# Third normalisation of four tiles on VectorE in place of ScalarE, and the last output sums in another order and on another engine

### What does this kernel compute?

```python
x = x + _layernorm(_L0_attn_ref(_layernorm(x), w_qkv, w_out))
x = x + _layernorm(_L0_ffn_ref(_layernorm(x), W_r, W_k, W_v, mu_r, mu_k))
# ffn:
x_prev = shift x by one position
xr = mu_r * x + (1.0 - mu_r) * x_prev
xk = mu_k * x + (1.0 - mu_k) * x_prev
r = sigmoid(xr @ W_r.T)
out = r * (square(relu(xk @ W_k.T)) @ W_v.T)
```

### What does the change do?

VectorE normalises the tiles i = 5 to 8 (with subtract and multiply, after the deviation "rstd3"), ScalarE those from 9 on; before, ScalarE had all from 5 on (after "nb3", the scaled mean). VectorE's wait for the tile buffer is ScalarE's of before. The output sum of tile 13 goes to GpSimd, the sums of tiles 13 and 14 have their place two slots earlier, and VectorE does its output sum of a slot before the last tile's scaling instead of behind it. Tile 13's sum has a semaphore of its own, which the store and the next user of the buffer wait for.

```diff
+LAST_OB = {13: 4, 14: 4}
...
                 if j % 2 == 1:
+                    g = 4 * sup + j // 2
                     for what in ("rstd4", "nb4", "t2", "ob", "store", "res"):
-                        table[(what, n + OUT_LAG[what])] = 4 * sup + j // 2
+                        lag = LAST_OB[g] if what == "ob" and g in LAST_OB else OUT_LAG[what]
+                        table[(what, n + lag)] = g
...
+            def written(eng, g):
+
+                if g == 15:
+                    eng.wait_ge(S["obl"], 1)
+                elif g == 13:
+                    eng.wait_ge(S["obp"], 1)
+                else:
+                    eng.wait_ge(S["ob"], g + 1 if g < 13 else g)
...
             def norm3(ve, i):
                 ve.wait_ge(S["rstd3"], i + 1)
-                if i >= 1:
+                if i >= 7:
+                    ve.wait_ge(S["mm"], mm_no("tx", i - 2))
+                elif i >= 5:
+                    ve.wait_ge(S["mm"], mm_no("qt", NT - 1))
+                elif i >= 1:
                     ve.wait_ge(S["mm"], mm_no("tx", i - 1))
...
-                                  ALU.add).then_inc(S["ob" if g < 15 else "obl"], 1)
+                                  ALU.add).then_inc(S["obp" if g == 13 else "ob" if g < 15 else "obl"], 1)
...
                 if h == 0 and g >= 2:
-                    ve.wait_ge(S["ob"], g - 1)
+                    written(ve, g - 2)
...
                     i = tile_at(n, "norm3")
-                    if i is not None and i < 5:
+                    if i is not None and i < 9:
                         norm3(ve, i)
...
                     if u is not None:
                         ff_out(ve, u)
+                    g = tile_at(n, "ob")
+                    if g is not None and g not in (13, 15):
+                        outputs(ve, g)
                     g = tile_at(n, "nb4")
                     if g == 15:
...
-                    g = tile_at(n, "ob")
-                    if g is not None and g < 15:
-                        outputs(ve, g)
                     u = tile_at(n, "mix")
...
                     i = tile_at(n, "norm3")
-                    if i is not None and i >= 5:
+                    if i is not None and i >= 9:
+                        if i == 9:
+                            sc.wait_ge(S["xl2"], i)
                         sc.wait_ge(S["nb3"], i - 4)
-                        sc.wait_ge(S["mm"], mm_no("tx", i - 2) if i >= 7 else mm_no("qt", NT - 1))
+                        sc.wait_ge(S["mm"], mm_no("tx", i - 2))
...
                     g = tile_at(n, "ob")
-                    if g == 15:
+                    if g in (13, 15):
                         outputs(gp, g)
```

More of the change, by code:

```diff
@@ L583, in sync_program @@
                         lo = SPLIT if g == 15 else 0
[L584 to L587, removed]
+                        written(sync, g)
                         sync.dma_start(out=d_out[g * 128:(g + 1) * 128, lo:1024], in_=res_tile(g)[:, lo:1024]).then_inc(
```

### What does the profiler show before the change?

The page is one execution under the profiler, slowest core; times in us unless marked ns, Lnnn a source line. Parts: engine busy times, 40 slices in busy tenths (PEclk is TensorE's granted clock), DMA queues, the critical chain, the costliest instruction groups (busy, mean ns, idle before and its releaser), DMA issues.

```text
span 678.6 us, 16138 instructions; the slowest of 8 cores (671.9 to 678.6 us)
## 1 busy us (share of the span) xinstructions
PE 602.3 (89%) x4680; PEld 321.1 (47%) x4680; DVE 516.6 (76%) x1071; ACT 506.4 (75%) x973; POOL 301.6 (44%) x332
## 2 busy tenths in 40 slices
PE   0868999999999999999999999996799799999991
PEld 0433455555555555555555555553454344444440
DVE  3574498999999998898899899885449758666155
ACT  1233789889999999889989988987775686863621
POOL 2664021441441353573474465342018998694012
PEclk9998999999999999999999999999799899999997
DMA  5999898999988999998998879798994154231502
GB/s 145 157 194 163 157 188 130 199 163 166 197 155 161 196 152 186 178 208 137 184 203 153 161 175 158 141 265 198 252 270 166 63 191 151 80 137 63 186 31 94
DMA packets 202741, 111.24 MB, mean 164 GB/s; under 512 B 181408, under 2 KB 184736, under 8 KB 202272
## 3 DMA queue, kind: packets, MB, share of 16 engines
q1 hardware_dynamic: 197536, 95.52, 64.1%
q0 software_dynamic: 5120, 14.68, 14.4%
HBM read 62.99 MB, written 23.59 MB: 128 GB/s over the span
## 4 chain that ended last, share of the span: by engine, by line
PE 50%; ACT 19%; issue 13%; DMA 6%; ACTq 4%; DVE 3%; DVEq 2%; POOL 1%; SPq 1%; POOLq 0%
PE PS L603 17%; ACT Pn L1081 11%; PE PS L794 8%; PE PS L780 8%; PE PS L809 7%; DMA wbig<-wqkv 4%; PE PS L662 4%; ACTq L1064 3%; PE PS L679 3%; PE PS L596 2%; PE PS L749 1%; DMA xb<-x_ext 1%; ACT xll L1134 1%; ACT qEO L1158 1%; ACT t L1173 1%
## 5 line engine op out<-in xcount | busy, mean ns | idle before, releaser
L843 DVE CUSTOM_DVE_ANT_0 sneg<-PS,mqs 128x640 f32<-128x640 f32 (+1 forms) x272 | 213.5, 811 | 43.0 <-PE PS L662 33.8
L1081 ACT ACTIVATE Pn<-sneg,nm 128x640 bf16<-128x640 f32 (+1 forms) x272 | 220.9, 814 | 22.7 <-DVE nm L843 22.5
L603 PE MATMUL PS<-wbig,xll 128*128 128x512 bf16 x768 | 181.8, 380 | 4.8 <-ACT qEO L1159 1.9
L1260 POOL TENSOR_TENSOR kqnat<-tmpAB 128x512 bf16<-128x512 f32 x74 | 94.4, 1277 | 82.7 <-DVE tmpAB L824 81.6
L603 PEld LDWEIGHTS PS<-wbig,xll 128*128 128x128 bf16 x768 | 69.9, 98 | 86.8 <-issue 13.9
L662 PE MATMUL PS<-kT,qEO 128*128 128x128 bf16 (+3 forms) x656 | 110.5, 276 | 0.2 <-DVE nm L843 0.2
L1230 POOL TENSOR_SCALAR st<-st 128x1 f32<-128x1 f32 x44 | 12.6, 286 | 169.2 <-ACT st L1065 163.5
L679 PE MATMUL PS<-v_nat,PT 128*128 128x64 bf16 x1344 | 61.3, 193 | 9.2 <-DVE nm L843 8.0
L679 PEld LDWEIGHTS PS<-v_nat,PT 128*128 128x128 bf16 x1344 | 54.0, 98 | 29.7 <-issue 13.4
L749 PE MATMUL PS<-wout_b,oTs 128*128 128x512 bf16 x272 | 64.2, 379 | 0.9 <-ACT x2T L1101 0.9
L662 PEld LDWEIGHTS PS<-kT,qEO 128*128 128x128 bf16 x656 | 50.8, 98 | 24.9 <-issue 2.0
(11 more groups left out here) (107 smaller groups left out, 970.2 us busy)
## 6 DMA issues: line engine op xcount, KB each, us to landing
xb<-x_ext SPq DMA_DIRECT2D x20, 512.0 KB, 6.2
x2spill<-xb SPq DMA_DIRECT2D x17, 512.0 KB, 5.3
wbig<-wqkv POOLq DMA_DIRECT2D x12, 512.0 KB, 23.7
wbig<-wff SPq DMA_DIRECT2D x12, 512.0 KB, 6.1
kT<-x2spill SPq DMA_DIRECT2D x9, 512.0 KB, 6.3
out<-kT SPq DMA_DIRECT2D x9, 512.0 KB, 2.7
tmpAB<-x2spill SPq DMA_DIRECT2D x7, 512.0 KB, 5.5
v_nat<-x2spill SPq DMA_DIRECT2D x7, 512.0 KB, 8.0
```

Source lines behind the costliest of these rows:

```text
L603: last = pe.matmul(PSf[:, col:col + 512], xlt_part(t, c * 128, 128), wslice(base, c, lo, 512), start=(c == 0), stop=(c == 7))
L843: ve.tensor_tensor_reduce(out=sneg[:, dst + lo:dst + 640], in0=PSf[:, col + lo:col + 640], in1=mqs[:, mcol + lo:mcol + 640], scale=-0.125, ...
L1081: sc.activation(Pn[:, dst + lo:dst + 640], sneg[:, src + lo:src + 640], AF.Exp, bias=nm[:, hc:hc + 1], scale=-1.0, accum_out=rs[:, hc:hc + ...
L1260: gp.tensor_tensor(dst[:, (i % 2) * 512:(i % 2) * 512 + 512], tmpA[:, toff:toff + 512], tmpB[:, toff:toff + 512], ALU.add).then_inc(S["nat ...
```

### How fast was the old version?

| what | value |
| --- | --- |
| time, median of 3 runs | 679.98 us (676.11 to 736.95) |
| profiled execution: time, span of its slowest core | 680.1 us, 678.6 us |
| PE, DVE, ACT, POOL busy in the span | 89%, 76%, 75%, 44% |
| chain that ended last: PE, ACT, issue, DVE | 50%, 19%, 13%, 3% |
| L1191, third normalisation on ACT, i = 5 to 16 | 12 of them, 1.23 us each; those of i = 5 to 8 start at 462.28, 472.63, 487.40 and 496.31 us |
| L880, third normalisation on DVE, i = 0 to 4 | 5 of them, 0.811 us each (median) |

### What was expected?

ScalarE was taken to bound the first half of the overlap stage. From 680.0 us, 2.7 us for normalisations, 0.5 us for clock and 2.0 us for the end were subtracted: 674.8 us, range 670 to 679.5 us.

### Did it help?

Faster: a run takes 1.0% less time than it did.

| what | before | after |
| --- | --- | --- |
| time, median of 6 runs | 679.06 us | 671.42 us |
| ratio of the times, 95% interval | | 0.9899 (0.9872 to 0.9927) |
| profiled execution: time, span of its slowest core | 680.1 us, 678.6 us (core 6) | 673.24 us, 671.7 us (core 7) |

The change makes the kernel 1.0% faster: 7.6 us, where 5.2 us were forecast. The time lies inside the range of 670 to 679.5 us.

What follows compares the result with a forecast made beforehand.

Steps and rivals of the forecast that it cites:

- the terms of the overlap stage: Last attention heads over first feed-forward products: moved normalisations save 0.5 + 1.1 + 1.1 = 2.7 us, clock perhaps 0.5 us more.
- those of the end: End of the kernel: moving the output sums of tiles 13 and 14 saves together about 2 us.
- The first tile: Overlap stage, tile 5's normalisation: VectorE must stand for the late deviation, so half of its 1.1 us is gained.
- The clock: Overlap stage: a TensorE that idles less should lose less clock, perhaps 0.5 us more.
- The other tiles: Overlap stage, tiles 6 to 8: two normalisations on the chain of waits save 1.1 us each, the last nothing.
- the fourth: Tile 8's normalisation, at 496 us: lies under a chain that is on TensorE by then, counted as nothing.
- The strongest way to the other side: Overlap stage: VectorE's stand at the first tile starves the exponentials, losing 3 us, to 682 us; no separate chance given.
- The end: After the last products: tile 13's and tile 14's moved output sums let the last store start sooner, about 2 us.
- Tile 13's sum off VectorE: Kernel end: this output sum (1.22 us) leaves VectorE ahead of the last two products, worth about 0.4 us.
- Tile 14's sum: Kernel end: this 2.02 us sum moves into the wait for the last deviation, so the last store can start sooner.

### Why was the prediction right, and where its terms were not?

The direction and the range held: 674.8 us was forecast, and 671.42 us was measured against 679.06 us before. The sum came out short, 5.2 us for 7.6 us: the terms of the overlap stage made 3.2 us where 4.6 us were measured, and those of the end 2.0 us where 3.4 us were. The range, 9.5 us wide, reached nearly up to the time before, so that the time fell inside it says little about the terms.

**The main cause: ScalarE no longer stands for tile 5's deviation, and TensorE keeps its clock.** In the kernel before, GpSimd's power for tile 5's deviation came 3.44 us late, ScalarE stood 1.63 us for it at the head of its queue, and then spent 1.1 us on the normalisation. TensorE, which needs ScalarE's relus, squares and exponentials, stood as well, and its granted clock fell to half: 8.5 us of the stage from the last projection product to the eighth relu of the first supertile's keys (mean of the cores) passed at that level, and eight matmuls of a key product took 3.23 us in place of 1.89 us. After the change it is 1.7 us, and the stage is 4.6 us shorter (39.9 to 35.3 us): TensorE idles 1.7 us less in it, and the same matmuls fill 2.8 us less. With tile 5's normalisation alone on VectorE, the stage lost 2.7 us, with the three other tiles alone 1.8 us. With no normalisation moved at all, and only one spare power on GpSimd ahead that took the 3.44 us away, it lost 3.3 us. That the clock falls with ScalarE's stand is seen on most cores, but not on all: in the four kernels that keep the stand, 31 of 32 cores had 6.8 to 10.2 us of the stage at half clock and one had none, with the same stands; in the four without it, 30 of 32 cores had 3.4 us or none, and two had 6.8 us.

**The first tile was mis-sized.** The prediction gave it "half of its 1.1 us", since VectorE would have to stand in ScalarE's place. It measured 2.7 us. The prediction priced the instruction and wrote that it "held ScalarE about as long", but not ScalarE's wait of 1.63 us in front of it, nor what the stand did to TensorE. The 2.7 us include clock won back: with this tile alone moved, the half clock in the stage fell from 9.0 to 2.6 us, so this shortfall and the next are largely one.

**The clock was mis-sized.** The prediction had "perhaps 0.5 us more" for it. Four cores of the kernel after ran the whole stage at full clock and took 34.6 us. The other four had 3.4 us of it at half clock and took 36.0 us on average. That makes 0.43 us lost per us at half clock, and by that price the 6.8 us won back are worth an estimated 2.9 of the 4.6 us. It is close to the 2.8 us by which the same matmuls came to fill less time.

**The other tiles were about right.** Tiles 6 and 7 were given 1.1 us each and the fourth nothing. The three moved alone gave 1.8 us, clock included. The fourth is indeed off the path: from the eighth to the ninth relu nothing changed (47.13 and 47.12 us).

**The strongest way to the other side began, and cost less than was gained.** It was that VectorE's stand at the first tile would starve the exponentials and lose 3 us, to 682 us. VectorE does stand 3.03 us for the deviation. But ScalarE still has two exponentials, a relu and a square to do by then, and is held up only once, 1.69 us, for statistics that VectorE delivers late; TensorE stands 1.70 us behind the row maxima. The net loss of 3 us did not come about, though what this stand still costs was not measured.

**The end was right for the issue of the last store, partly by luck, and missed its landing.** "Together about 2 us" measured 2.20 us (8.68 to 6.48 us from TensorE's end to that issue), but by other shares, whose errors cancelled. Tile 13's sum off VectorE was put at 0.4 us and came to 1.04 us by difference, because VectorE reaches the last product 0.18 us after TensorE's end in place of 1.23 us. Tile 14's sum, which was left some 1.6 us of the 2 us, gave 1.16 us when moved alone, for in its new place it holds up GpSimd's step to the last deviation (1.01 us in place of 0.19 us). A further 1.2 us was not in the sum: the last piece of 192 KB landed 1.9 us after its issue in place of 3.2 us. Tile 14's store of 512 KB had gone out 0.9 us in front of it (672.47 and 673.37 us) and now goes out 3.3 us in front (664.60 and 667.88 us); with tile 14's sum alone moved, the time from that issue to the end fell from 5.1 to 3.9 us too.

**A small loss was not foreseen.** From the ninth relu to TensorE's end the kernel after is 0.36 us slower. The five cores whose granted clock was at half for 6.7 to 6.8 us between the eighth and the ninth relu took 123.5 to 123.9 us there, the three with 3.4 us of it 123.2 us. In the kernel before two cores had 6.8 us. Whether this belongs to the change is not shown: with tile 14's sum alone moved, five cores had 6.8 us as well, and the mean was 123.44 us against 123.20 us before.

What stays open is why GpSimd's power came 3.44 us late, and where that time went when a spare power stood ahead of it: it shows in no row there, and GpSimd next waits 6.68 us for VectorE, in which a delay would not be seen. Why one core kept its full clock with the same stands is open too. The whole change together with the spare power was not tried.

### What carries over to other kernels?

When an engine stands at the head of its queue for a small value, price the stand and what it does to the engine that feeds on it, TensorE's clock included, and not the instruction behind it: 2.7 us came from the tile that was priced at 0.5 us, most of it the same matmuls done in less time. Before work is moved to escape a wait, look at the wait itself, for one spare instruction on GpSimd gave 3.3 of the 4.3 us that moving four tiles gave. At the end of a kernel, keep large stores away from the last small one, and look at what else runs in a "free" wait before an instruction is put there: the moved sum held up GpSimd's step in it by 0.8 us.

### What did the runs show of the hardware?

GpSimd's power for the deviation starts 3.44 us behind the instruction in front of it the first time, on every core of every run without the spare power, and 0.15 us behind it where the spare power had started 7.6 us sooner.

A VectorE sum with two inputs in SBUF and a GpSimd instruction hold each other up. GpSimd's 128x1 instruction took 0.19 us alone and 1.01 us beside such a sum, ending with it; before the change, the sum of 1.23 us took 2.02 us beside GpSimd's. The Trainium skill, in "SBUF — State Buffer", section "Who interferes with whom", says that a VectorE instruction with two SBUF inputs contends with a GpSimd instruction that reads SBUF, that the port pair they share is an exclusive lock, and that the order of issue decides which one blocks. These rows agree in both orders.

The 192 KB store took 3.2 us to land with a store of 512 KB issued 0.9 us ahead of it, and 1.9 us with that store 3.3 us ahead. A store of 320 KB went out between the two in both kernels.

The same stands of TensorE went with a fall of its granted clock to half on one core (a product of eight matmuls took 3.42 us) and with the full clock on another core of the same execution (1.89 us).
